# The cross-attention stage of a decoder layer rebuilt on transposed scores

## What was changed

`self_phase` and the expert phases stay. `attention_phase` and `pipeline` are replaced by `cross_phase`. k and q are projected transposed, for four sequences at once, and v per sequence (`unit`). ScalarE adds the biases of q and k on the way out of PSUM. The scores come out with context tokens on partitions, from 32-row tiles. VectorE bounds them on the way from PSUM to SBUF (`bounded`), and ScalarE takes the exponential in place in SBUF (`exps`). The sums of the probabilities are matmuls with a constant `pick`, inverted on VectorE and spread over the head's rows by matmuls with a constant `spread`. The product with v is computed with features on partitions, so it isn't transposed for the output projection. Routing is done for groups of up to four sequences, in three steps (`rank_experts`, `choose_experts`, `place_tokens`). Loops are unrolled. `matmul3` and `transpose4` are unchanged.

```diff
-def attention_phase(nc, cross, x_in, ctx_in, pieces, vecs, out_x, stage, loaded_before, route=None, const=None,
-                    ahead=None):
...
+CROSS_GROUPS = ((0, 4), (4, 8), (8, 11), (11, 14), (14, 15), (15, 16))
+SCATTER_STEP = (7, 8, 9, 10, 11, 12, 13, 14, 14, 15, 15, 16, 16, 16, 17, 18)
+DRAIN = 3
+def cross_units(t):
+    q, r = divmod(t, XQ)
+    n = q + 1
+    if n >= QUADS:
+        return []
+    return ([("k", n, 0), ("k", n, 1), ("k", n, 2)],
+            [("k", n, 3), ("v", XQ * n), ("v", XQ * n + 1)],
+            [("v", XQ * n + 2), ("v", XQ * n + 3), ("q", n, 0)],
+            [("q", n, 1), ("q", n, 2), ("q", n, 3)])[r]
+def cross_fresh(t):
+    q, r = divmod(t, XQ)
+    if q + 1 >= QUADS:
+        return []
+    return [XQ * (q + 1) + s for s in ((0,), (1, 2), (3,), ())[r]]
+def group_steps(g):
+    last = CROSS_GROUPS[g][1] - 1
+    return (last + 2, last + 3, last + 4) if g < 3 else (last + 2, last + 2, last + 3)
+def cross_phase(nc, x_in, ctx_in, pieces, vecs, out_x, stage, loaded_before, route, ident):
...
+        pj = ring(pb, "pj", 2)
+        sc = ring(pb, "sc", HPC)
+        ex = ring(pb, "ex", 2)
...
+        @block.gpsimd
...
+            def attn_lo(t):
+                pool.wait_ge(s_ah, t + 1)
+                if t:
+                    pool.wait_ge(s_pj, filled(("o", t - 1)))
+                pool.tensor_tensor(aT[1][:].rearrange("p c s -> p (c s)"), attn[:],
+                                   aT[0][:].rearrange("p c s -> p (c s)").bitcast(F32), ALU.subtract).then_inc(s_al, 1)
+            def delta_factor(t):
+                pool.wait_ge(s_var2, t + 1)
+                lk(pool.tensor_tensor(fac[:], mv2[:, 1:2], rs2[:], ALU.mult))
+                lk(pool.tensor_tensor(fac[:], fac[:], eps[:], ALU.add))
+                lk(pool.tensor_tensor(fac[:], fac[:], minus_half[:], ALU.pow))
+                pool.tensor_tensor(fac[:], fac[:], rs[:], ALU.mult).then_inc(s_fac, 1)
...
+            for t in range(BATCH + DRAIN):
+                if 1 <= t <= BATCH:
+                    attn_lo(t - 1)
+                for m in cross_context(t):
+                    context_lo(m)
+                if t < BATCH:
+                    residual(t)
+                    for m in cross_fresh(t + 1):
+                        inv_std(m)
+                if 1 <= t <= BATCH:
+                    delta_factor(t - 1)
+                    final_rstd(t - 1)
+                if t == min(SCATTER_STEP):
+                    pool.wait_ge(s_zero, 16)
+                for b in range(BATCH):
+                    if SCATTER_STEP[b] == t:
+                        scatter(b)
+        @block.scalar
...
+            def exps(t, j):
+                act.wait_ge(s_clip, HPC * t + j + 1)
+                act.activation(prT[:, j, :, :], prT[:, j, :, :], ACT.Exp,
+                               scale=attend[:, t:t + 1], bias=not_bias[:, t:t + 1]).then_inc(s_exp, 1)
+            def unit_out(use):
+                if use[0] == "v":
+                    return
+                kind, q, i = use
+                act.wait_ge(s_pj, filled(use))
+                if kind == "q" and q:
+                    act.wait_ge(s_sc, XQ * q)
+                if kind == "k" and q >= 2:
+                    act.wait_ge(s_sc, XQ * (q - 1))
+                dst, b, scale = (qT, bias_q, SCALE) if kind == "q" else (kT[q % 2], bias_k, 1.0)
+                act.activation(dst[:, i, :], pj[bank_of(use)][:], ACT.Identity, bias=b[:, i:i + 1],
+                               scale=scale).then_inc(s_pr[bank_of(use)], 1)
...
+        @block.vector
...
+            def bounded(t, j):
+                dve.wait_ge(s_sc, t + 1)
+                if t:
+                    dve.wait_ge(s_pv, t)
+                dve.tensor_scalar(prT[:, j, :, :], sc[j][:].rearrange("p (c s) -> p c s", c=KC), -CLIP, CLIP, ALU.max,
+                                  ALU.min).then_inc(s_clip, 1)
+            def row_sums(t):
+                dve.wait_ge(s_sum, t + 1)
+                if t:
+                    dve.wait_ge(s_rb, t)
+                dve.reciprocal(rinv[:], ex[1][:, 0:P]).then_inc(s_er[1], 1)
+            def attn_out(t):
+                dve.wait_ge(s_pv, t + 1)
+                dve.wait_ge(s_er[1], exchanged(1, ("rb", t)))
+                if t:
+                    dve.wait_ge(s_al, t)
+                dve.tensor_tensor(attn[:], ex[0][:], rb[:], ALU.mult).then_inc(s_er[0], 1)
+            def output(t):
+                use = ("o", t)
+                dve.wait_ge(s_pj, filled(use))
+                dve.tensor_tensor(dlt, pj[bank_of(use)][:], bias_out[:], ALU.add).then_inc(s_pr[bank_of(use)], 1)
+                dve.wait_ge(s_pr[bank_of(use)], emptied(use))
+                link(dve.bn_stats(stats2[:], dlt))
                 step_aside()
+                dve.bn_aggr(mv2[:], stats2[:]).then_inc(s_var2, 1)
+            def delta(t):
+                dve.wait_ge(s_fac, t + 1)
+                link(dve.scalar_tensor_tensor(dlt, dlt, mv2[:, 0:1], gamma[:], ALU.subtract, ALU.mult))
+                dve.wait_ge(s_xb, t + 1)
+                if t >= 2:
+                    dve.wait_ge(s_st[t % 2], 16 * (t // 2))
+                dve.scalar_tensor_tensor(x3[t % 2][:], dlt, fac[:, 0:1], xb[t % 2][:], ALU.mult, ALU.add).then_inc(s_x3, 1)
+                dve.wait_ge(s_x3, t + 1)
+                link(dve.bn_stats(stats3[:], x3[t % 2][:]))
                 step_aside()
+                dve.bn_aggr(mv3[:], stats3[:]).then_inc(s_var3, 1)
+            def final_norm(t):
+                dve.wait_ge(s_rstd3, t + 1)
+                if t >= 2:
+                    dve.wait_ge(s_stf[t % 2], 16 * (t // 2))
+                    dve.wait_ge(s_ft, t - 1)
+                dve.tensor_scalar(xf[t % 2], x3[t % 2][:], mv3[:, 0:1], rstd3[:, 0:1], ALU.subtract,
+                                  ALU.mult).then_inc(s_xf, 1)
...
+            def rank_experts(g):
+                a, b = CROSS_GROUPS[g]
+                n = b - a
+                pr = prob[g % 2][:, 0:n, :]
+                grouped = pr.rearrange("p t (g n) -> p (t g) n", g=GROUPS)
+                dve.wait_ge(s_er[1], exchanged(1, ("lg", b - 1)))
+                link(dve.reciprocal(lsum[:, a:b], lsum[:, a:b]))
+                link(dve.tensor_tensor(pr, pr, lsum[:, a:b].unsqueeze(2).broadcast_to([P, n, E]), ALU.mult))
...
+            def choose_experts(g):
+                a, b = CROSS_GROUPS[g]
+                n = b - a
+                pr = prob[g % 2]
+                step_aside()
+                for i in range(n):
+                    ins = dve.max(top[:, i, :], pr[:, i, :])
+                link(ins)
...
+            def place_tokens(g):
+                a, b = CROSS_GROUPS[g]
+                n = b - a
+                cols = slice(a * TOPK, b * TOPK)
+                m = slice(0, n * TOPK)
+                dve.wait_ge(s_pos, g + 1)
+                dve.tensor_reduce(lmax[:, 0:n], ex[0][0:E, 0:n * P].rearrange("p (t s) -> p t s", s=P), AX,
+                                  ALU.max).then_inc(s_er[0], 1)
+                link(dve.tensor_tensor(posn[:, 0:n, :], ex[1][:, 0:n * E].rearrange("p (t e) -> p t e", e=E),
+                                       count[:].unsqueeze(1).broadcast_to([P, n, E]), ALU.add))
+                dve.tensor_tensor(count[:], ex[1][:, n * E:(n + 1) * E], count[:], ALU.add).then_inc(s_er[1], 1)
+                for i in range(n):
+                    one = onehot[:, i * TOPK * E:(i + 1) * TOPK * E].rearrange("p (k e) -> p k e", k=TOPK)
+                    ins = dve.tensor_tensor(one, one, posn[:, i, :].unsqueeze(1).broadcast_to([P, TOPK, E]), ALU.mult)
+                link(ins)
...
+            for t in range(BATCH + DRAIN):
+                units = cross_units(t)
+                fresh = cross_fresh(t)
+                ahead = cross_fresh(t + 1)
+                if t < BATCH:
+                    bounded(t, 0)
+                    bounded(t, 1)
+                if 1 <= t <= BATCH:
+                    attn_out(t - 1)
+                if t < BATCH:
+                    bounded(t, 2)
+                    bounded(t, 3)
+                for u in units[0:1]:
+                    unit_out(u)
+                for g in range(NG):
+                    if group_steps(g)[1] == t and group_steps(g)[0] < t:
+                        choose_experts(g)
+                for m in ahead:
+                    norm_stats(m)
+                for m in fresh[0:1]:
+                    x_lo(m)
+                for u in units[1:2]:
+                    unit_out(u)
+                for m in fresh[1:2]:
+                    x_lo(m)
+                if 2 <= t < BATCH + 2:
+                    final_lo(t - 2)
+                for m in ahead:
+                    normed(m)
+                if 1 <= t <= BATCH:
+                    output(t - 1)
+                if 2 <= t < BATCH + 2:
+                    route_max(t - 2)
+                if 1 <= t <= BATCH:
+                    delta(t - 1)
+                for g in range(NG):
```

(149 more changed lines are left out.)

1159 lines of the change are left out of this document (525 added, 634 removed).

## What the kernel has to compute

```python
x = x + attn(layernorm(x), Wqkv, bqkv, Wo, bo)
# cross-attention, 16 heads of 32, 128 context tokens
q, k, v = layernorm(x) @ Wq.T + bq, ctx @ Wk.T + bk, ctx @ Wv.T + bv
scores = clip(einsum('bhsd,bhtd->bhst', q, k) / sqrt(32), -50, 50)
scores = clip(where(mask, scores, -10000.0), -50, 50)
probs = softmax(scores)
probs = probs / (probs.sum(-1) + 1e-8)
delta = clip(residual_scale, 0, 0.3) * (einsum('bhst,bhtd->bhsd', probs, v) @ Wo.T + bo)
x = x + layernorm(delta) * ln_gamma + ln_beta
# routing
p = softmax(layernorm(x) @ gate_weight.T)          # 64 experts in 8 groups
# best 3 groups by their best expert, then the best 6 experts in them,
# and each token's running position in its experts' lists, capped at 192
```

## The kernel as it stood

| | us |
|---|---|
| median of 3 runs | 1806.73 (1806.2 to 1806.83) |
| the profiled execution's own time | 1812.91 |
| its span in the trace | 1811.2 |
| cross-attention phase, from about 315 to 796 | about 481 |

### Profiler output for the unedited kernel

The page is one execution under the profiler, slowest core; times in us unless marked ns, Lnnn a source line. Parts: engine busy times, 40 slices in busy tenths (PEclk is TensorE's granted clock), DMA queues, the critical chain, the costliest instruction groups (busy, mean ns, idle before and its releaser), DMA issues. The chain is left out here.

```text
span 1811.2 us, 30096 instructions
## 1 busy us (share of the span) xinstructions
PE 1642.5 (91%) x9681; PEld 1363.2 (75%) x9681; DVE 1303.6 (72%) x2535; ACT 918.2 (51%) x1780; POOL 660.7 (36%) x918
## 2 busy tenths in 40 slices
PE   5999986699999999519999999999999999798986
PEld 3788864577777777418888888888888888576774
DVE  5677664568788887528888888888888888454465
ACT  3566653433333333017777777777777777312110
POOL 1222221323454344343433343344434442323553
PEclk9999998799888898559999999999999999899998
DMA  5012111411111010048777777777777775424653
GB/s 180 18 42 76 36 36 42 128 46 40 41 48 46 29 41 24 24 144 318 251 258 260 261 261 260 259 255 261 257 252 248 261 252 192 145 72 138 208 183 108
DMA packets 107439, 271.82 MB, mean 150 GB/s; under 512 B 16432, under 2 KB 16560, under 8 KB 107376
## 3 DMA queue, kind: packets, MB, share of 16 engines
q1 hardware_dynamic: 86544, 218.46, 34.7%
q0 software_dynamic: 18496, 50.45, 8.8%
q10 hardware_dynamic: 2336, 2.10, 0.4%
HBM read 228.91 MB, written 42.04 MB: 150 GB/s over the span
## 5 line engine op out<-in xcount | busy, mean ns | idle before, releaser
L1701 POOL TENSOR_TENSOR e_hid<-e_h_raw,e_hid 128x192 fp32r<-128x192 f32 (+1 forms) x192 | 177.7, 926 | 410.3 <-ACT e_hid L1757 409.6
L1915 PE MATMUL e_gu<-e_xT_hi_lo,e_wg 128*128 128x384 f32 (+1 forms) x768 | 231.0, 356 | 2.1 <-DVE e_total L1828 1.1
L1915 PE MATMUL e_gu<-e_xT_hi_lo,e_wu 128*128 128x384 f32 (+1 forms) x768 | 229.2, 354 | 0.0
L1917 PE MATMUL e_gu<-e_xT_hi_lo,e_wg 128*128 128x192 f32 (+1 forms) x768 | 193.0, 251 | 0.0
L1917 PE MATMUL e_gu<-e_xT_hi_lo,e_wu 128*128 128x192 f32 (+1 forms) x768 | 192.9, 251 | 0.0
L1828 DVE TENSOR_TENSOR e_total<-e_gu,e_low 128x384 f32<-128x384 f32 (+1 forms) x192 | 106.2, 553 | 106.6 <-ACT e_low L1752 106.6
L93 PE MATMUL e_dn<-e_wd,e_hid 128*96 128x512 f32 (+1 forms) x384 | 154.1, 401 | 0.2 <-POOL e_hid L1701 0.2
L95 PE MATMUL e_dn<-e_wd,e_hid 128*96 128x512 f32 (+1 forms) x384 | 151.4, 394 | 0.0
L94 PE MATMUL e_dn<-e_wd,e_hid 128*96 128x512 f32 (+1 forms) x384 | 150.4, 392 | 0.0
L1915 PEld LDWEIGHTS e_gu<-e_xT_hi_lo,e_wg 128*128 128x128 f32 (+1 forms) x768 | 138.0, 180 | 7.4 <-DVE e_total L1828 1.3
L1917 PEld LDWEIGHTS e_gu<-e_xT_hi_lo,e_wg 128*128 128x128 f32 (+1 forms) x768 | 139.8, 182 | 1.5
(11 more groups left out here) (274 smaller groups left out, 4282.5 us busy)
## 6 DMA issues: line engine op xcount, KB each, us to landing
e_raw_g<-in_L_ffn_Wg_dram SPq DMA_DIRECT2D x64, 704.0 KB, 6.4
e_raw_u<-in_L_ffn_Wu_dram SPq DMA_DIRECT2D x64, 704.0 KB, 7.9
e_raw_d<-in_L_ffn_Wd_dram SPq DMA_DIRECT2D x64, 512.0 KB, 4.2
y_dram<-e_y SPq DMA_DIRECT2D x64, 384.0 KB, 8.0
e_raw_d<-in_L_ffn_Wd_dram SPq DMA_DIRECT2D x64, 192.0 KB, 4.6
s_x<-in_x_dram SPq DMA_DIRECT2D x16, 256.0 KB, 3.4
s_xr<-in_x_dram SPq DMA_DIRECT2D x16, 256.0 KB, 3.8
x_dram<-s_x SPq DMA_DIRECT2D x16, 256.0 KB, 2.2
```

The costliest lines, as they stand in the source:

```text
L1701: pool.tensor_tensor(hid[b][1][0:n, c, :], h_raw[b][0:n, c, :], hid[b][0][0:n, c, :].bitcast(F32), ALU.subtract).then_inc(s_hl, 1)
L1915: pe.matmul(bank[0:n, 0:2 * CAP], w[b][0][:, k, m:m + n], xT[:, :, k, toks], start=k == 0, stop=False)
L1917: ins = pe.matmul(bank[0:n, 0:CAP], w[b][1][:, k, m:m + n], xT[:, 0, k, toks], start=False, stop=k == KC - 1)
```

## Measured

New time over old: 1.004, so close to no change.

The changed kernel takes 1815.5 us (median of 25 runs) against 1809.13 us of the kernel before on the same chip: a ratio of 1.004, with a 95% interval of 1.0028 to 1.0051. (The 1806.73 us of the first table was a median of three runs.) I had forecast 1739 us. The profiled execution has a span of 1815.2 us against 1811.2 us.

The account below looks back on a forecast made before the run. TensorE was taken to bound the cross-attention phase before the change; after it, a loop through TensorE and VectorE. Start 55, turns 240 and 68, tail 50 gave 413 us in place of 481, so 1739 us, 8 in 10 between 1698 and 1780.

Parts of the forecast that it names:

- TensorE's work: Cross-attention phase: TensorE's work estimated at 17 us per turn, where a turn took about 25 us before.
- VectorE's work: Cross-attention phase: 13 us of plain work and 5 us of routing per turn, the four bounds costing 0.68 us each.
- the last four turns: Cross-attention turns without projections: 17 us each on average, 4 x 17 = 68 us.
- the tail: Serial end of the cross-attention phase: near 50 us, the old one being mostly waiting.
- the loop of the other turns: Twelve turns with projections: row sums to output projection about 10 us, then VectorE 9 to 15; about 20 us on average.
- the start: Start of the cross-attention phase: about 55 us of the sum.
- The strongest case against: Cross-attention: grouped routing on VectorE stalls TensorE, clock stays near 0.67, turns grow to 27 us: 1843 us; slower 0.04.

## Looking back

### Why the prediction of 1739 us was wrong

The main cause of the measured outcome: the rewrite took about 5 us of TensorE's work out of each of 16 sequences, but a turn (the work between two row sums) is set by a chain through four engines, and the end of the phase by GpSimd's queue of indirect stores. The chain is 22.4 us long where TensorE has some 17.3 us of work. Against the kernel before, the turns gained 36.1 us, the start lost 29.4 and the end 12.9. With the layer norm of the cross-attention output left out, 1.6 us of VectorE's work per sequence and a wait for GpSimd in the middle of that chain, the kernel took 0.9829 of the time before (the changed one 1.004). With one indirect store per sequence in place of six it took 0.9859, with both 0.9681.

The prediction added up 55 us of start, 240 for the twelve turns with projections, 68 for the last four and 50 of tail: 413 us. The trace gives 61, 257, 98 and 71: 487 us, against 481 before. The steps that failed are the last four turns (30 us too short) and the tail (21), then the loop of the other turns (17) and the start (6).

**TensorE's work.** The prediction put it at 17 us a turn, from the self-attention phase, which is built the same way. Busy time, clock and length of a turn give 17.3. This part was right, and the total of it didn't matter. A projection unit is a quarter of q or k for four sequences, or v of one, and a turn has up to three. With 8 of 12 matmuls left out of the third of them, the one behind the output projection, 20 us in all, the ratio was 1.0055, no faster.

**VectorE's work.** The prediction had 13 us of plain work and 5 of routing a turn; between 420 and 600 us it was about 15 us together. The four bounds of the scores per sequence were counted in it. They cost 0.670 us each, as foretold, but they stand where VectorE would wait anyway, in the part of a turn whose length TensorE sets. Without them the ratio was 1.0016, 1.5 us in the trace for 43 us of work. That VectorE bounds the scores is not what the change pays for.

**The loop in the turns with projections.** The prediction named the loop, row sums to output projection to delta to row sums, and gave it 20 us on average: about 10 us to the end of the output projection, then 9 us, or up to 15 with a routing step. The mechanism was right and the term was mis-sized: the mean of the eleven full turns was 22.4 us. The first part took 12.3 us on average and never less than 10.8, with TensorE at work nearly throughout, and 12.8 to 14.1 us where its granted clock was 0.76 to 0.87. The second part took 10.2 us on average, 7.0 to 7.6 without and 10.5 to 15.9 with routing or a long wait. So most of what was missing lies in front of the delta. Behind it waits at GpSimd come in, whose queue goes in order: VectorE's waits for GpSimd sum to 28.2 us in these turns. In the turn at 424 us GpSimd's reciprocal square root came behind context splitting and a residual, VectorE waited 4.4 us, and it read the output projection 3.6 us after it had ended. The Trainium skill's page "PSUM — Partial Sum Buffer", under "Engine vs sequencer instructions", says that the queues of ScalarE, VectorE and GpSimd are strict FIFO. The trace agrees: an operation whose input was ready waited 6.2 us on GpSimd until the last of twelve stores ahead of it was out. Eleven turns of 2.4 us make 27 us, of which the short first turn (9.8 us) gave 10 back.

**The last four turns.** They were given 17 us each, because they have no units left to project. This step failed. The last four intervals were 22.5, 19.3, 25.3 and 31.5 us, 98 us in place of 68. The prediction left out what fills the place of the units: the ranking, choice and placing of the last groups on VectorE (3 to 9 us in each of these turns), and 14.2 us of TensorE's waits for the low part of the attention output, which stands on GpSimd behind up to twelve stores. TensorE's clock was 0.67 between 660 and 740 us. With the ranking put behind the row sums the last interval was 23.4 us in place of 31.5; with one store per sequence the last two were 21.5 and 26.1. With both, the four sum to 80.7 us, so these two causes explain 18 of the 30 us. The rest stays open.

**The tail.** It was given 50 us after the last turn, by the length of the old one, whose waits I took for latency. It took 71 us from the last row sums, and 50.9 us with one store per sequence: the missing term is GpSimd's stores. GpSimd issued 30 of them back to back to 793 us, 15 us after the last slots were known. Before the change each sequence was routed by itself, the first store stood at 431.1 us and 18 stood after 740 us. Routing in groups puts the first store at 541.2 us and moves the others to the end, where an engine that is 37% busy over the whole kernel becomes the limit. An earlier end of the last turn doesn't help by itself: with the ranking late, the last row sums came 10.7 us earlier, but the slots with which these 30 stores begin only 2.4 us, and the phase ended 2.3 us earlier, ratio 1.0032.

**The start.** I counted 55 us of it in the sum and never set it beside the old one. The first scores are read on VectorE at 375.7 us against 346.3, because twelve projection units for four sequences stand before them in place of three for one. These 29.4 us are most of what the turns gained. That the units are the reason is read from the order of the code; no run changed the start.

**The strongest case against** named grouped routing that stalls TensorE, with turns of 27 us and 1843 us. "Slower" had a chance of 4%, "same" of 2%. Its direction was right: routing and stores did stall TensorE. Its size was not: the turns reached 22.4 and 24.6 us, and 27 us in only two of them. Both chances were too small for a forecast whose gain hung on the length of a chain that was estimated and not read.

What stays open: how much of the turns is the low clock itself, since no run held the clock up alone, and whether the 10 us that the late ranking gives in the trace would reach the time with the stores out of the way (the ratios were 0.9858 and 0.9859, with intervals of 14 us or less).

### What to carry to other kernels

When a rewrite frees the busiest engine, walk one turn from a buffer's use to its next use, through every engine's queue in program order, and price that chain with its handshakes. Work left out beside the chain was worth next to nothing (63 us of it, bounds and matmuls, gave some 5 us in the traces). Work left out in it was worth its duration and the waits that went with it (26 us of VectorE's work and a wait of some 1.4 us in each turn gave 38 us). Moving work in one engine's order is no gain by itself when the order of the others stays: with the output projection one unit earlier the kernel took 1842.6 us, over 20 us more. Ask of each engine with a low average share where its work will pile up: a queue of 96 stores of 1.26 us fits under the turns only while they start early enough. And set the new start and tail beside the old ones, since batching four sequences moves work into both.

### What the runs showed of the hardware that I had not expected

- An indirect store of 128 rows of 4 bytes holds GpSimd's queue for 1.26 us (0.96 us and a gap of 0.30 us), without change from the first to the last of 30. The Trainium skill's page "DMA: Bandwidth & Descriptors", under "Anatomy of one DMA — SWDGE (gpsimd) path", calls descriptor generation small and variable. No row here splits the 0.96 us, but 30 such stores in a row hold the queue for 38 us, which is not small.
- In the kernels with six indirect stores per sequence, the step from the direct store of the last tokens to the next phase takes 7.55 to 7.9 us (7.55 in the changed kernel, 7.88 in the one before); in the three with one store it takes 2.95 us. That direct store is issued only when all indirect ones have reported, so their number seems to matter after they have landed; no run isolates why.
- TensorE's clock was lower where it waited more, in the two stretches compared: from 660 to 740 us it was busy half of the time and was granted 0.67, in self-attention (150 to 180 us) it was busy throughout and was granted 1.00. Matmuls of 512 columns in the chain start 0.43 us apart around 712 us in place of 0.23 around 430 us. No run changed the one without the other.
